# Attention and output projection of a transformer layer: one reciprocal for two heads, a fourth buffer for the exponentials, transposes two tiles behind

## What was changed

The two reciprocals of a unit, one for each head, become one over both banks, and the first product no longer counts as a writer of its bank. The ring `er` gets a fourth buffer; the reload of `x` into that memory waits for the buffers that now lie there. In the output projection a tile is transposed once more than two tiles are pending, where it was three.

```diff
@@ -186,7 +186,7 @@
     A0 = 20480
     qraw = [sb("qraw0", [128, 2048], BF16, 20480), sb("qraw1", [128, 2048], BF16, 24576)]
     swp = [sb("swp0", [128, 2048], BF16, 28672), sb("swp1", [128, 2048], BF16, 32768)]
-    Er = [sb(f"er{k}", [128, 1024], BF16, 38912 + 2048 * k) for k in range(3)]
+    Er = [sb(f"er{k}", [128, 1024], BF16, 36864 + 2048 * k) for k in range(4)]
     cosb = sb("cosb", [128, 2048], BF16, 45056)
     sinb = sb("sinb", [128, 2048], BF16, 49152)
     WA = sb("wa", [128, 8192], BF16, 53248)
@@ -437,8 +437,8 @@
     for j in (2, 3):
         sw_ = "swp0" if j == 2 else "swp1"
         x_deps[j] = [f"{sw_}_{d0}" for d0 in (0, 32, 64, 96)]
-    x_deps[4] = ["E0"]
-    x_deps[5] = ["E1", "E2"]
+    x_deps[4] = ["E0", "E1"]
+    x_deps[5] = ["E2", "E3"]
     x_deps[6] = ["cosb"]
     x_deps[7] = ["sinb"]
     for j in range(8, 12):
@@ -521,16 +521,13 @@
 
             def tail_maker(p=p, ic=ic, psO=psO, otokA=otokA, otokB=otokB):
                 A("dve", (lambda psO=psO: lambda v: v.reciprocal(
-                    DENl[64:128, 0:512], psO[64:128, 0:512]))(),
-                  reads=[otokA], writes=["denl"], name=f"rcpA{p}_{ic}")
+                    DENl[64:128, :], psO[64:128, :]))(),
+                  reads=[otokA, otokB], writes=["denl"], name=f"rcp{p}_{ic}")
                 A("dve", (lambda p=p, ic=ic, psO=psO: lambda v: v.tensor_mul(
                     B_ao[0:64, 2048 * p + 512 * ic:2048 * p + 512 * ic + 512],
                     psO[0:64, 0:512], DENl[64:128, 0:512]))(),
-                  reads=[otokA, "denl", "h1t"], writes=["ao", otokA], name=f"nmA{p}_{ic}")
+                  reads=[otokA, "denl", "h1t"], writes=["ao"], name=f"nmA{p}_{ic}")
                 at_sl = slice(512 * (ic % 2), 512 * (ic % 2) + 512)
-                A("dve", (lambda psO=psO: lambda v: v.reciprocal(
-                    DENl[64:128, 512:1024], psO[64:128, 512:1024]))(),
-                  reads=[otokB], writes=["denl"], name=f"rcpB{p}_{ic}")
                 A("dve", (lambda p=p, ic=ic, psO=psO, at_sl=at_sl: lambda v: v.tensor_mul(
                     aotmp[0:64, at_sl], psO[0:64, 512:1024], DENl[64:128, 512:1024]))(),
                   reads=[otokB, "denl"], writes=[f"aot{ic % 2}", otokB], name=f"nmB{p}_{ic}")
@@ -551,7 +548,7 @@
             if p == 0 and ic > 0:
                 emit_vproj(range(4 * ic, 4 * ic + 4))
             cur_unit[0] = (p, ic)
-        emitters[(p, ic)][0](J, idx % 3)
+        emitters[(p, ic)][0](J, idx % 4)
 
     do_scores(0)
     prev_unit = None
@@ -562,7 +559,7 @@
             if unit_tail[0] is not None:
                 unit_tail[0](); unit_tail[0] = None
             prev_unit = (p, ic)
-        emitters[(p, ic)][1](J, i % 3)
+        emitters[(p, ic)][1](J, i % 4)
         if J == 4 * ic + 3:
             unit_tail[0] = emitters[(p, ic)][2]
     if unit_tail[0] is not None:
@@ -626,7 +623,7 @@
             a, sb_ = pend2_s2.pop(0)
             ln_stage2(*a, sbase=sb_)
         pend2.append((tt, n))
-        if len(pend2) > 3:
+        if len(pend2) > 2:
             jj, nn = pend2.pop(0)
             psum = psO0 if nn % 2 == 0 else psO1
             pst = ("ps4", "ps5") if nn % 2 == 0 else ("ps6", "ps7")
```

## The program it belongs to

```python
# per batch element: x [2048, 1024], 16 heads of 64
h   = layernorm(x)
q, k, v = split_heads(h @ Wq), split_heads(h @ Wk), split_heads(h @ Wv)
q, k = rope(q), rope(k)
sim = where(causal, q @ k.T * 64**-0.5, -inf)
x   = x + merge_heads(softmax(sim) @ v) @ Wo + bo
h   = layernorm(x)
hp  = shift h down by one token (zeros first)
r   = sigmoid((mu_r * h + (1 - mu_r) * hp) @ W_r.T)
kk  = square(relu((mu_k * h + (1 - mu_k) * hp) @ W_k.T))
out = x + r * (kk @ W_v.T)
```

## Baseline

| | before |
|---|---|
| time, median of 2 runs | 978.71 us (976.57 to 980.85) |
| profiled execution, its own time | 974.01 us |
| its span (slowest core; cores 962.3 to 972.3) | 972.3 us |
| PE busy | 757.7 us (78%) |
| DVE busy | 587.3 us (60%) |
| ACT busy | 435.8 us (45%) |
| mean granted clock of the cores | 0.94 to 0.95 |

### Its profile

The page is one execution under the profiler, slowest core; times in us unless marked ns, Lnnn a source line. Parts: engine busy times, 40 slices in busy tenths (PEclk is TensorE's granted clock), DMA queues, the critical chain, the costliest instruction groups (busy, mean ns, idle before and its releaser), DMA issues.

```text
span 972.3 us, 13083 instructions; the slowest of 8 cores (962.3 to 972.3 us)
## 1 busy us (share of the span) xinstructions
PE 757.7 (78%) x4288; PEld 300.1 (31%) x4288; DVE 587.3 (60%) x772; ACT 435.8 (45%) x580; POOL 42.9 (4%) x83
## 2 busy tenths in 40 slices
PE   0215999979999787878787878785999399397998
PEld 0112444433333222222222222221344144143443
DVE  3454443562554848494758484846788887056587
ACT  3444332311246686867585868680544233022200
POOL 3100001000000000000400000000000100101000
PEclk9999999987999898989898999996999699699999
DMA  7970337320000000000770000001000500500533
GB/s 175 185 175 31 74 79 130 87 65 1 3 4 3 6 7 6 6 6 6 156 247 6 6 6 6 6 7 46 1 1 1 87 0 1 87 0 4 127 152 152
DMA packets 21122, 52.31 MB, mean 54 GB/s; under 512 B 3360, under 2 KB 5408, under 8 KB 21056
## 3 DMA queue, kind: packets, MB, share of 16 engines
q0 software_dynamic: 10816, 24.20, 13.0%
q1 hardware_dynamic: 8704, 23.07, 7.8%
q10 hardware_dynamic: 1536, 4.20, 1.9%
HBM read 47.26 MB, written 8.39 MB: 57 GB/s over the span
## 4 chain that ended last, share of the span: by engine, by line
PE 59%; ACT 13%; DVE 12%; DMA 9%; issue 5%; POOL 0%; DVEq 0%; ACTq 0%; SPq 0%; POOLq 0%
ACT er L491 12%; PE psO L505 11%; PE psA L474 5%; DMA xri<-x 5%; PE psO L402 5%; PE psA L601 3%; PE psA L352 3%; DVE denl L531 3%; PE psB L601 3%; PE psO L769 3%; PE psB L352 2%; PE psA L402 2%; DMA swp<-qraw 2%; PE psO L724 2%; PE psB L402 2%
## 5 line engine op out<-in xcount | busy, mean ns | idle before, releaser
L505 PE MATMUL psO<-er,vsb 128*64 128x512 bf16 (+3 forms) x640 | 183.0, 366 | 79.0 <-ACT er L491 54.7
L491 ACT ACTIVATE er<-psA 128x1024 bf16<-128x1024 f32 (+1 forms) x160 | 150.1, 938 | 138.3 <-PE psA L479 98.3
L513 PE MATMUL psO<-er,ones 128*64 128x512 bf16 (+3 forms) x640 | 188.8, 376 | 0.0
L523 DVE RECIPROCAL denl<-psO 64x512 f32<-64x512 f32 x32 | 107.5, 3360 | 100.9 <-PE psO L513 99.0
L491 ACT ACTIVATE er<-psB 128x1024 bf16<-128x1024 f32 (+2 forms) x160 | 136.0, 850 | 13.8 <-PE psB L488 9.8
L531 DVE RECIPROCAL denl<-psO 64x512 f32<-64x512 f32 x32 | 107.5, 3361 | 5.5 <-PE psA L479 1.5
L505 PEld LDWEIGHTS psO<-er,vsb 128*64 128x64 bf16 x640 | 47.9, 109 | 149.0 <-issue 142.4
L320 PE MATMUL psO<-idb,hs 128*128 128x128 bf16 x128 | 16.2, 306 | 73.3 <-ACT hs L305 70.9
L479 PE MATMUL psA<-qt,kt 64*128 64x512 bf16 (+1 forms) x160 | 61.3, 383 | 0.0
L474 PE MATMUL psA<-qt,kt 64*128 64x512 bf16 (+1 forms) x160 | 61.3, 383 | 0.0
L418 DVE TENSOR_TENSOR swp<-swp,sinb 128x2048 bf16<-128x2048 bf16 x16 | 19.6, 1225 | 66.4 <-DMA swp<-qraw 58.4
(11 more groups left out here) (130 smaller groups left out, 1206.2 us busy)
## 6 DMA issues: line engine op xcount, KB each, us to landing
xri<-x SPq DMA_DIRECT2D x16, 512.0 KB, 6.2
ax<-x POOLq DMA_DIRECT2D x16, 512.0 KB, 11.6
out<-ax SPq DMA_DIRECT2D x16, 512.0 KB, 2.7
swp<-qraw ACTq DMA_DIRECT2D x24, 128.0 KB, 2.3
swp<-qraw SPq DMA_DIRECT2D x24, 128.0 KB, 2.5
wa<-wq POOLq DMA_DIRECT2D x8, 256.0 KB, 13.5
wb<-wk POOLq DMA_DIRECT2D x8, 256.0 KB, 13.7
wa<-wv POOLq DMA_DIRECT2D x8, 256.0 KB, 11.0
```

What stands on the lines that cost most here:

```text
L491: A("act", (lambda sreg=sreg, es=es, w=w: lambda sc: sc.activation(es[:, :].rearrange("p (a b) -> p a b", a=2)[:, :, 0:w], sreg[:, :].rear ...
L505: lambda t: t.matmul(psO[0:64, ocol + rel:ocol + rel + w], E_v[:, 1024 * J + 64 * h:1024 * J + 64 * h + 64], es[:, ecol:ecol + w], start=( ...
L513: lambda t: t.matmul(psO[64:128, ocol + rel:ocol + rel + w], ones128[:, 0:64], es[:, ecol:ecol + w], start=(J == 0), stop=(J == nJ - 1), t ...
L523: A("dve", (lambda psO=psO: lambda v: v.reciprocal(DENl[64:128, 0:512], psO[64:128, 0:512]))(), reads=[otokA], writes=["denl"], name=f"rcp ...
```

## Measured

The kernel needs nearly the same time, 0.46% less.

| | before | after |
|---|---|---|
| time, median | 976.45 us | 971.87 us |
| profiled execution, span of the slowest core | 972.3 us | 971.0 us |
| mean span of the 8 cores | 967.7 us | 966.6 us |
| DVE busy | 587.3 us (772 instructions) | 579.2 us (740) |
| attention, first scores to the start of the last product, median core | 430.0 us | 422.6 us |

The ratio of after to before is 0.9954, 95% interval 0.9939 to 0.9969: 0.46% or 4.5 us faster, clear of noise and well within 2%. The time before is now the median of 20 runs; the 978.71 us ahead of the prediction was that of two. One profiled span says little about so small a difference; the stages, read from all eight cores, say more. Attention gained 7.4 us and the gap behind it 0.5 us, and the output projection gave 3.7 us back.

A forecast was written before the change was run, and what follows sets the result against it. It took attention as one TensorE stream, idle almost only for ScalarE's exponential (54.7 us), VectorE's normalisation mostly off that path. Terms -1 + 0 + 0.5 us on 978.71 us gave 978 us, range 973 to 983.

The forecast's parts named there:

- The place: Attention, unit 1 of each of 8 head pairs: TensorE waits for unit 3's PSUM buffer, 23.0 us in all, 2.9 us a time.
- one start and one gap, 0.2 to 0.3 us: VectorE's normalisation chain of 8.5 us: all that one reciprocal of 1024 columns saves over two of 512.
- a later start of 0.1 to 0.2 us: Merged reciprocal: it starts only when the last matmuls of both halves are done, 0.1 to 0.2 us later.
- net 0 to 0.15 us a pair: Merged reciprocal in attention: saving less later start, 0 to 0.15 us for each head pair, at most 1 us in all.
- The fourth buffer: Exponentials in attention: removes no wait, 0 us, since waits for ScalarE are for the result, not a free buffer.
- The transposes: Output projection, two tiles behind: TensorE waits some 0.3 us once, then keeps VectorE's pace; cost 0 to 1 us.

## Review

### Why the prediction was wrong

The prediction was 978 us, 0.5 us less than before, with a range of 973 to 983; measured were 971.87 us, 4.5 us less than before. About 2 of the 6 us between the two are the starting point, which the first two runs put at 978.71 us and 20 runs at 976.45. The other 4 are terms that the sum had too small or lacked.

**The main cause of the measured outcome** is the merged reciprocal, which shortens what TensorE waits for on VectorE at the start of unit 1 in seven of the eight pairs of heads: 3.5 us in six of them, and 2.8 us in pair 4, where it also covers a wait for a copy. With the merged reciprocal alone, the kernel measured 0.9955 of the time before, the same as the whole change at 0.9954, and attention took 423.2 us against 430.0. With the fourth buffer alone it measured 0.9999, and with the earlier transposes alone 1.0022.

**The place was right, the size was not.** The prediction said that the merging acts only where unit 1 needs the buffer of unit 3, and the trace agrees: units 1 (and unit 2 of pair 4) hold 6.3 of the 7.4 us. There are seven such places and not eight, and TensorE waited mostly 3.2 us in one and not 2.9. The prediction put the saving at "one start and one gap, 0.2 to 0.3 us", less a later start of 0.1 to 0.2 us, so 0 to 0.15 us a pair and at most 1 us in all. The chain of reciprocals and products went from 8.53 to 8.01 us, 0.52 us less: 0.16 from the reciprocal itself (6.72 to 6.56 us), 0.17 from the gap ahead of the second reciprocal, and the rest where the second product, which now waits for nothing new, starts 0.07 us before the first ends instead of 0.10 us after the second reciprocal. The later start was 0.07 us: the reciprocal began 0.45 us after the start of head A's last product, where it had been 0.38. That leaves 0.45 us in each place. Units 1 of six pairs became 0.59 us shorter each, 3.5 us together; the other 0.14 us was not traced, and TensorE's mean granted clock in these units was 0.80 instead of 0.79.

The step that failed was this term of the sum, net 0 to 0.15 us a pair: it counted instructions and not the waits between them. The Trainium skill, in "VectorE: DVE Perf Modes", section "The DRAIN you can't avoid", says that a semaphore after each of eight copies cost nothing extra, and also that an operation that is not held starts earlier. These traces bear out the second and not the first: with a wait on the operation just ahead the next one mostly starts 0.10 or 0.17 us after its end, without one 0.07 to 0.08 us before it where both are reciprocals or both products, and the measurement decides. Two reciprocals one behind the other, with no wait between them, made the chain 7.88 us, less than one instruction did.

**A term was missing: the wait for a copy.** The first product of a unit waited for the copy of the unit before, since both were recorded as writers of one token. That costs nothing while the copy is quick; in pair 4, where the reload of `x` is under way, the product stood idle 2.66 us for it. A reciprocal of 6.56 us covers that wait. Units 1 and 2 of that pair went from 28.77 to 25.98 us. With a token of its own for the copy and both reciprocals kept they took 26.66 us, so 2.1 of the 2.8 us were this wait. That kernel as a whole was no faster, 1.0002 of the time before: the units 1 of the other six pairs took 1.2 us longer together, at a lower granted clock (0.76 on average instead of 0.79).

**The fourth buffer**: "removes no wait" was right for all but three exponentials of 320, which cost 0.28 us each. That is 0.8 us in the trace and nothing in the timed runs.

**The transposes**: the mechanism was right and the size, 0 to 1 us, too small. TensorE does wait for the normalised tile, but not once: it waits again, 0.2 or 0.3 us, when VectorE falls behind, where the slack of a third tile had absorbed that. With the transposes moved alone the stage took 105.4 us against 103.8.

**The other missing term: TensorE's clock.** The prediction took all durations as fixed. At the start of the output projection TensorE comes out of 10.3 to 10.8 us of idle time and runs at 1.2 GHz. Before the change the first two tiles lay 6.9 to 7.1 us apart on six cores and 4.73 us on two; after it 8.97 us on all eight, 2.0 us more on the median core, and seven of eight cores did the same with the merged reciprocal alone. With matmuls that fill the idle time the granted clock was 1.00 from the first matmul of the projection and the stage took 103.0 us instead of 107.5. The Trainium skill, in "TensorE: Matmul & The Clock Gate", part 1, "The HAM clock gate", says that the throttled level is the default and that activity releases it; the filled gap agrees. What no run here settles is why the merged kernel's slow stretch is longer after a slightly shorter idle time.

Added up on the median core: attention -7.4 us, the gap behind it -0.5, the clock +2.0, the transposes +1.7. That is -4.2 us, against 4.5 us in the timed runs. The agreement says less than it seems to: the stretch behind the output projection, 198.8 us before and 201.1 us after in one profiled execution each, is left out. With it the mean spans differ by 1.1 us only. With only the merged reciprocal that stretch took 201.2 us and with only the fourth buffer 201.4, so it goes with no one part of the change, and its cause stays open.

### What to carry to other kernels

When operations on one engine form a chain that another engine waits for, count the waits between neighbours before counting instructions: independent operations placed next to each other, each with its own token, can do as well as a merged one (here 7.88 us against 8.01). Look for operations that share a token but not memory, and look where DMA traffic is heavy, since elsewhere such a wait may cost nothing and not be seen. A small gain ahead of an idle gap of TensorE can be paid back behind it, so read the granted clock of the stretch that follows the gap before believing a gain, and keep one tile of slack between engines that run at nearly the same pace.

### What the runs showed of the hardware

- The low clock behind an idle gap does not follow the length of the gap. After 10.12 us of idle time on core 0, TensorE was back at 1.00 within 3.2 us (two reciprocals one behind the other); after 10.78 us, within 8.5 us (before); after 10.32 us the clock was 0.50 for the first 9.0 us and 0.54 for the next 3.7 (merged reciprocal alone). The eight cores of one kernel differ too: 4.73 us on two and 6.9 to 7.1 us on six for the same two tiles.
- A reciprocal of float32 from PSUM takes 6.25 ns for each column (6.56 less 3.36 us over 512 columns) and 0.16 us beside that, where a product of 512 columns takes 0.68 us.
- Between operations of VectorE on all eight cores: a product that waits for the reciprocal just ahead starts 0.10 or 0.17 us after its end in most cases. With no wait, a second reciprocal starts 0.08 us before the first ends (256 of 256), a second product 0.07 or 0.08 us before, and a product behind a reciprocal that it does not wait for 0.03 us after (251 of 256).
